# Sorting with payloads moved by predicated copies instead of arithmetic

## What was changed

An exchange no longer subtracts, multiplies by the mask and adds the difference to the payload halves (two subtractions, one product, one sum). The comparison is written to PSUM, ScalarE copies the payload's lower half aside (`vold`), and two predicated copies of VectorE move the upper half down and the saved half up. The payload has semaphores of its own: `s_vx` counts predicated copies, `s_vc` ScalarE's copies. After a transposition ScalarE, not VectorE, copies the payload out of PSUM. A merge's two sign multiplications become one. The zeros are written from SyncE's queue from a smaller tile that is read five times.

```diff
+            zt = ntab_d.rearrange("n f -> (n f)").rearrange("(z p k c) -> z p k c", p=ZP, c=ZR, k=ZC // ZR)
+            for z in range(NZ):
+                sp.dma_start(zt[z], zeros.unsqueeze(1).to_broadcast([ZP, ZC // ZR, ZR])).then_inc(s_z, 16)
...
+            for k in range(7, 1, -1):
+                ch(V.tensor_tensor(sgn[k], sgn[k], sgn[k - 1], ALU.mult))
+            ch(V.tensor_tensor(signs[:, 1:7], sgnp[:, 1:7], sgnp[:, 0:6], ALU.mult))
...
-                ch.note(V.tensor_tensor(m, ka, kb, ALU.is_gt))
-                ch.note(V.tensor_tensor(d, vb, va, ALU.subtract))
+                step, n = payload_at[k, m]
+                gt = bank(2 + step % 2)[:, 0:128].rearrange("p (n s) -> p n s", s=stride)
+                old = vold.rearrange("p (n s) -> p n s", s=stride)
+                ch.note(V.tensor_tensor(gt, ka, kb, ALU.is_gt))
                 ch.note(V.tensor_tensor(na, ka, kb, ALU.min))
-                dve.wait_ge(s_dve, ch.at - 1)
-                ch.note(V.tensor_tensor(d, d, m, ALU.mult))
                 ch.note(V.tensor_tensor(nb, ka, kb, ALU.max))
-                dve.wait_ge(s_dve, ch.at - 1)
-                ch.note(V.tensor_tensor(va, va, d, ALU.add))
-                ch(V.tensor_tensor(vb, vb, d, ALU.subtract))
+                dve.wait_ge(s_vc, step + 1)
+                dve.wait_ge(s_dve, ch.at - 2)
+                V.copy_predicated(va, gt.bitcast(I32), vb).then_inc(s_vx, 1)
+                dve.wait_ge(s_vx, n + 1)
+                V.copy_predicated(vb, gt.bitcast(I32), old).then_inc(s_vx, 1)
+                ch.join()
...
-                apply_sign(kbuf[at], k - 1)
-                apply_sign(kbuf[at], k)
+                apply_signs(kbuf[at], k)
...
-                    ch.note(V.tensor_copy(kT[bt], bank(0)[:, 0:SC]))
-                    ch(V.tensor_copy(vT, bank(1)[:, 0:SC]))
+                    ch(V.tensor_copy(kT[bt], bank(0)[:, 0:SC]))
...
+            for step, (k, m, n) in enumerate(SORT):                      # ScalarE
+                v, low = (vT, 8) if m > 7 else (vbuf, 0)
+                if k > 8 and m in (k - 1, 7):
+                    turns += 1
+                    act.wait_ge(s_xv, turns)
+                    A.copy(v, bank(1)[:, 0:SC]).then_inc(s_vl, 1)
+                    act.wait_ge(s_vl, turns)
+                elif n > 0:
+                    act.wait_ge(s_vx, n)
+                stride = 1 << (m - low)
+                A.copy(vold.rearrange("p (n s) -> p n s", s=stride),
+                       v.rearrange("p (n t s) -> p n t s", t=2, s=stride)[:, :, 0, :]).then_inc(s_vc, 1)
...
                     for c in range(2):                                   # TensorE
-                        T.transpose(ps[0][:, c, :], kk[:, c * P:(c + 1) * P], ident[:, :])
+                        ins = T.transpose(ps[0][:, c, :], kk[:, c * P:(c + 1) * P], ident[:, :])
+                    ins.then_inc(s_xp, 1)
+                    pe.wait_ge(s_vx, payload_at[i + 9, i + 8 if way == 0 else 7][1])
+                    for c in range(2):
                         ins = T.transpose(ps[1][:, c, :], vv[:, c * P:(c + 1) * P], ident[:, :])
-                    ins.then_inc(s_xp, 1)
+                    ins.then_inc(s_xv, 1)
```

More of the change, by code:

```diff
@@ L36 @@
 DROWS = P * DC
-ZP, ZC = 80, 5375
+ZP, ZC, ZR = 80, 5375, 1075
 NZ = N * DP // (ZP * ZC)
@@ L197, in gnn_kernel @@
         vT = flat[:, 5 * SC:6 * SC]
-        swapm = flat[:, 6 * SC:6 * SC + 128]
-        swapd = flat[:, 7 * SC:7 * SC + 128]
+        vold = flat[:, 6 * SC:6 * SC + 128]
+        signs = flat[:, 7 * SC:7 * SC + 9]
+        sgn7 = flat[:, 49 * SC:50 * SC]
         raws = [flat[:, (8 + i) * SC:(9 + i) * SC].bitcast(I32) for i in range(3)]
@@ L222, in gnn_kernel @@
         he = upper[:, XE * DE * D:(XE + 1) * DE * D].rearrange("p (n f) -> p n f", f=D)
-        zeros = upper[0:ZP, 0:ZC]
+        zeros = upper[0:ZP, 0:ZR]
         xd = [hr[:, w * DC:(w + 1) * DC, :] for w in range(2)]
@@ L256, in gnn_kernel @@
         s_srt = sem("s_srt")
+        s_vx = sem("s_vx")
+        s_vc = sem("s_vc")
+        s_xv = sem("s_xv")
+        s_vb = sem("s_vb")
+        s_vl = sem("s_vl")
         s_xp = sem("s_xp")
@@ L308, in gnn_kernel @@
         s_pace = sem("s_pace")
+        SORT = []
+        done = 0
+        for k in range(1, LOGN + 1):
+            for m in range(k - 1, 7, -1):
+                SORT.append((k, m, done + 2 * (k - 1 - m)))
+            done += 2 * max(k - 8, 0)
+            for m in range(min(k, 8) - 1, -1, -1):
+                SORT.append((k, m, done + 2 * (min(k, 8) - 1 - m)))
+            done += 2 * min(k, 8)
+        payload_at = {(k, m): (i, n) for i, (k, m, n) in enumerate(SORT)}
         block = ctx.enter_context(nc.Block())
@@ L371, in _ @@
             sp.dma_start(emb[:, :], edge_emb[:, :]).then_inc(s_cl, 16)
+            sp.wait_ge(s_zm, 1)
+            sp.dma_start(agg_d[1][0:GT, :], zeros[0:GT, 0:DP]).then_inc(s_z, 16)
+            zt = ntab_d.rearrange("n f -> (n f)").rearrange("(z p k c) -> z p k c", p=ZP, c=ZR, k=ZC // ZR)
+            for z in range(NZ):
+                sp.dma_start(zt[z], zeros.unsqueeze(1).to_broadcast([ZP, ZC // ZR, ZR])).then_inc(s_z, 16)
             sp.wait_ge(s_go, 1)
@@ L691, in dense @@
                         work()
-            dve.wait_ge(s_ld, 16 * 3)
-            ch.note(V.tensor_copy(kbuf[0], raws[0]))
-            ch.note(V.scalar_tensor_tensor(vbuf, raws[1], float(NREL), raws[2], ALU.mult, ALU.add))
             dve.wait_ge(s_const, 11)
@@ L699, in _, with exchange @@
                 ch.note(V.tensor_scalar(pbits[:, k:k + 1], pbits[:, 8:9], k, 1, ALU.logical_shift_right, ALU.bitwise_and))
+            ch.note(V.tensor_copy(sgn7, sgn[7]))
             ch.join()
-            ch(V.tensor_scalar(sgnp[:, 0:8], pbits[:, 0:8], -2.0, 1.0, ALU.mult, ALU.add))
-            def exchange(a_buf, b_buf, v, stride):
+            ch.note(V.tensor_scalar(sgnp[:, 0:8], pbits[:, 0:8], -2.0, 1.0, ALU.mult, ALU.add))
+            for k in range(7, 1, -1):
+                ch(V.tensor_tensor(sgn[k], sgn[k], sgn[k - 1], ALU.mult))
+            ch(V.tensor_tensor(signs[:, 1:7], sgnp[:, 1:7], sgnp[:, 0:6], ALU.mult))
+            dve.wait_ge(s_ld, 16 * 3)
+            ch(V.tensor_copy(kbuf[0], raws[0]))
+            V.scalar_tensor_tensor(vbuf, raws[1], float(NREL), raws[2], ALU.mult, ALU.add).then_inc(s_vb, 1)
+            def exchange(k, m, a_buf, b_buf, v, stride):
                 def halves(t):
@@ L711, in exchange, with apply_signs @@
                 va, vb = halves(v)
-                m = swapm.rearrange("p (n s) -> p n s", s=stride)
-                d = swapd.rearrange("p (n s) -> p n s", s=stride)
-                ch.note(V.tensor_tensor(m, ka, kb, ALU.is_gt))
-                ch.note(V.tensor_tensor(d, vb, va, ALU.subtract))
+                step, n = payload_at[k, m]
+                gt = bank(2 + step % 2)[:, 0:128].rearrange("p (n s) -> p n s", s=stride)
+                old = vold.rearrange("p (n s) -> p n s", s=stride)
+                ch.note(V.tensor_tensor(gt, ka, kb, ALU.is_gt))
                 ch.note(V.tensor_tensor(na, ka, kb, ALU.min))
-                dve.wait_ge(s_dve, ch.at - 1)
-                ch.note(V.tensor_tensor(d, d, m, ALU.mult))
                 ch.note(V.tensor_tensor(nb, ka, kb, ALU.max))
-                dve.wait_ge(s_dve, ch.at - 1)
-                ch.note(V.tensor_tensor(va, va, d, ALU.add))
-                ch(V.tensor_tensor(vb, vb, d, ALU.subtract))
-            def apply_sign(t, k):
-                if 1 <= k < 8:
-                    ch(V.tensor_tensor(t, t, sgn[k], ALU.mult))
-                elif 8 <= k < LOGN:
-                    ch(V.tensor_scalar(t, t, sgnp[:, k - 8:k - 7], None, ALU.mult))
+                dve.wait_ge(s_vc, step + 1)
[4 more added lines that the diff above has]
+                ch.join()
+            def apply_signs(t, k):
+                if k == 1:
+                    ch(V.tensor_tensor(t, t, sgn[1], ALU.mult))
+                elif k < 8:
+                    ch(V.tensor_tensor(t, t, sgn[k], ALU.mult))
+                elif k == 8:
+                    ch(V.scalar_tensor_tensor(t, t, sgnp[:, 0:1], sgn7, ALU.mult, ALU.mult))
+                elif k < LOGN:
+                    ch(V.tensor_scalar(t, t, signs[:, k - 8:k - 7], None, ALU.mult))
+                else:
+                    ch(V.tensor_scalar(t, t, sgnp[:, LOGN - 9:LOGN - 8], None, ALU.mult))
             at, hand = 0, 0
             for k in range(1, LOGN + 1):
-                apply_sign(kbuf[at], k - 1)
-                apply_sign(kbuf[at], k)
+                apply_signs(kbuf[at], k)
                 if k > 8:
@@ L739, in _ @@
                     bt = (k - 8) % 2
-                    ch.note(V.tensor_copy(kT[bt], bank(0)[:, 0:SC]))
-                    ch(V.tensor_copy(vT, bank(1)[:, 0:SC]))
+                    ch(V.tensor_copy(kT[bt], bank(0)[:, 0:SC]))
                     for m in range(k - 1, 7, -1):
```

(12 more changed lines are left out.)

## The program it belongs to

```python
def ref(agg, edge_emb, q_w, k_w, (head, tail), edge_type):   # 25000 edges, 50000 nodes x 128
    rel = edge_emb[edge_type]                                # 64 types
    for _ in range(3):
        h, t = agg[head], agg[tail]
        att = sum((h @ q_w) * tanh(rel * t @ k_w), axis=1)
        w = segment_softmax(att, head)
        agg = segment_sum(w[:, None] * rel * t, head) / max(count, 1)
        agg = agg / max(norm(agg), 1e-12)
        out = out + agg + entity_emb
```

## The kernel as it stood

| what | value |
|---|---|
| median of 3 runs | 2190.16 us (2186.81 to 2199.8) |
| the profiled execution | 2178.09 us, its span 2176.1 us |
| VectorE busy (DVE) | 1329.5 us, 61% of the span |
| GpSimd busy (POOL) | 1237.6 us, 57% |
| TensorE busy (PE) | 1093.8 us, 50% |
| ScalarE busy (ACT) | 801.7 us, 37% |
| 20 to 60 us: DVE, ACT, PE busy | 38.89, 1.55, 0.00 us of 40 |
| 180 to 220 us: DVE, ACT, PE busy | 35.33, 0.00, 3.35 us of 40 |
| granted TensorE clock, whole span | 0.692 |

### One profiled run, no edit

One profiled execution on the slowest core, in us unless ns is written; L12 is line 12 of the kernel. 1 busy time (PEld: TensorE's weight loads), 2 busy tenths in 40 slices (PEclk: granted clock), 3 DMA queues, 4 the chain that ended last, 5 costly groups with the idle time before them and its releaser, 6 DMA issues. The chain is left out here.

```text
span 2176.1 us, 22846 instructions
## 1 busy us (share of the span) xinstructions
PE 1093.8 (50%) x5076; PEld 894.0 (41%) x5076; DVE 1329.5 (61%) x5932; ACT 801.7 (37%) x2503; POOL 1237.6 (57%) x1218
## 2 busy tenths in 40 slices
PE   0010135445478555574404659868534579686420
PEld 0000123233366444473303447758523367576310
DVE  8888676577644666628805643573845552788870
ACT  0000056666633556416603321452823322524420
POOL 1000377776755777737777777600057676567776
PEclk9999985666565767655556876875767676755555
DMA  8800344554422433215425754511279996657771
GB/s 226 243 15 0 130 149 165 197 184 163 145 80 83 110 99 125 96 43 174 169 94 170 219 164 130 150 71 37 108 183 164 198 168 133 166 159 207 209 204 35
DMA packets 194444, 302.79 MB, mean 139 GB/s; under 512 B 31284, under 2 KB 113536, under 8 KB 189652
## 3 DMA queue, kind: packets, MB, share of 16 engines
q1 hardware_dynamic: 154460, 202.55, 28.6%
q0 software_dynamic: 38400, 72.99, 16.7%
q10 hardware_dynamic: 1448, 25.80, 4.3%
HBM read 175.78 MB, written 130.86 MB: 141 GB/s over the span
## 5 line engine op out<-in xcount | busy, mean ns | idle before, releaser
L550 POOL DMA_INDIRECT tr<-in_x_dram,tidx x200 | 202.4, 1012 | 353.2 <-DVEq L778 236.1
L1325 PE MATMUL ps<-rt,wr 128*125 128x128 f32 x1200 | 262.8, 392 | 264.1 <-DVE wr L935 153.9
L1325 PEld LDWEIGHTS ps<-rt,wr 128*125 128x125 f32 x1200 | 232.5, 290 | 287.5 <-DVE wr L935 171.1
L550 POOL DMA_INDIRECT tr<-agg_d,tidx x200 | 196.4, 982 | 258.2 <-issue 234.2
L1262 PE MATMUL ps<-ident,rt 128*128 128x128 f32 x600 | 131.4, 359 | 388.6 <-DVE rt L997 320.9
L1151 ACT ACTIVATE sqj<-ps,invc 125x128 bf16<-125x128 f32 x600 | 214.6, 384 | 289.8 <-PE ps L1325 289.6
L562 POOL DMA_INDIRECT out_dram<-rt,lidx x200 | 211.5, 1057 | 90.1 <-issue 60.3
L1262 PEld LDWEIGHTS ps<-ident,rt 128*128 128x128 f32 x600 | 93.2, 188 | 412.5 <-DVE rt L997 337.7
L562 POOL DMA_INDIRECT ntab_d<-rt,lidx x200 | 209.3, 1046 | 93.1 <-issue 59.6
L550 POOL DMA_INDIRECT xr<-in_x_dram,hidx x200 | 208.5, 1043 | 63.7 <-issue 63.1
L997 DVE TENSOR_TENSOR rt<-tr,relr 128x512 f32<-128x512 f32 x150 | 101.4, 689 | 232.0 <-ACT hr L1102 185.9
(11 more groups left out here) (222 smaller groups left out, 2164.9 us busy)
## 6 DMA issues: line engine op xcount, KB each, us to landing
agg_d<-rt SPq DMA_DIRECT2D x100, 258.0 KB, 2.4
xr<-agg_d SPq DMA_DIRECT2D x100, 258.0 KB, 3.7
relr<-rel_d SPq DMA_DIRECT2D x100, 256.0 KB, 4.6
ntab_d<-rt ACTq DMA_DIRECT2D x15, 1679.7 KB
rt<-in_x_dram SPq DMA_DIRECT2D x13, 1024.0 KB, 6.3
out_dram<-rt SPq DMA_DIRECT2D x13, 1024.0 KB, 4.1
acc_d<-xr SPq DMA_DIRECT2D x50, 258.0 KB, 3.3
rel_d<-relr SPq DMA_DIRECT2D x50, 256.0 KB, 3.3
```

Of the source, the lines that this page charges most:

```text
L550: G.indirect_dma_start(out=row, out_offset=None, in_=table[:, :], in_offset=bass.IndirectOffsetOnAxis(ap=idx[:, n:n + 1], axis=0)).then_in ...
L1325: ins = T.matmul(ps[B_T + j % 2][0:R, t, :], wr[:, (j % 2) * GT + t, 0:R], rt[:, j * GT + t, 0:D], start=True, stop=True)
```

## Timing with the edit

Faster: a run takes 2.7% less time than it did.

The changed kernel takes 2132.87 us, the median of 6 runs (2129.13 to 2145.74), against 2188.48 us for the kernel before, the median of its 6. The ratio is 0.9733 with a 95% interval of 0.9696 to 0.9769: 2.7% faster.

A forecast was written before the change was run, and what follows sets the result against it. The sort, with VectorE its only busy engine, was taken to hold back everything behind it; savings of 43 + 9 + 5 - 1 = 56 us take 2190 to 2134 us, with 2112 to 2164 expected eight times in ten.

The forecast's parts named there:

- The sum of 56 us: Whole kernel: 43 us from steps, 9 from handovers, 5 from signs, less 1 for building products; from 2190 to 2134 us.
- The sort stands alone at the front: Start of the kernel: GpSimd's first gather at 247 us waits for the sort, so its savings move everything behind forward equally.
- Two operations fewer and one dependent pair make a step of 1.12 us: Each sort exchange: five VectorE instructions, four at 0.20 us and one dependent at 0.32, where a step took 1.54 us.
- A predicated copy costs what another operation of its shape costs: VectorE's payload swap: a predicated copy assumed to cost the same as another 128x128 operation, which no row showed.
- The detour over ScalarE adds 0.06 us a step: Sort exchange: ScalarE's copy and two semaphores end near 0.6 us, about the key operations' length; 0.06 us a step added.
- The 43 us forecast for the steps: All 120 sort steps: 1.18 us each, 0.36 us less than before, together 43 us.
- The handovers give 9 us: 14 handovers: each loses VectorE's second copy, about 0.34 us, and some 0.3 us of idle time before the key copy.
- the signs 5: Merges of the sort: thirteen sign operations fewer at about 0.4 us each give 5 us.
- Building the sign products costs 1 us net: Sort preparation: products cost about 3 us, mostly while VectorE waits for inputs and GpSimd, so 1 us was charged.
- The zeros have time to spare and change nothing: Writes of zeros: over 100 us to spare, so no effect on the time was expected.
- Strongest way to slower: Sort steps: double-time predicated copies and an unhidden ScalarE detour make steps 1.8 us, 2208 us total; chance of slower 0.04.

## Afterwards

### Why the prediction came out right, point by point

The main cause of the 55.6 us is the shorter exchange. With the arithmetic swap of the payload put back alone, the first gather starts 41.2 us later (232.88 us instead of 191.66) and the ratio to the kernel before goes from 0.9733 to 0.9925 (2178.58 us against 2195.47 on the same chip). With ScalarE's copy of the old half given to VectorE instead, the gather starts 17.1 us later, so that copy is 17.1 of the 41.2. The other 24.1 are two things that no run parts: predicated copies in place of arithmetic, and a next comparison that no longer waits for the payload (by estimate up to 12 us). The remaining 14.3 us lie in the handovers, the signs and the start of the sort. They are read from the two timelines, with no run for each. (A handover is one transposition of keys and payload between the two layouts of the sort.)

The sum of 56 us met the measured 55.6 through terms that missed in both directions: the steps gave 6 us less than forecast, the handovers and signs 4 more, the start of the sort 2 more. That these cancel is luck.

- *The sort stands alone at the front, so its loss moves everything forward one for one.* Right as far as the runs resolve it. The gather started 55.5 us earlier and the medians differ by 55.6. In the changed kernel and five altered forms of it the gather's start ranged over 88 us, and the time less that start stayed within 19 us.
- *Two operations fewer and one dependent pair make a step of 1.12 us.* Right where an exchange is between places 4 or more apart, behind another exchange: 1.13 to 1.15 us.
- *A predicated copy costs what another operation of its shape costs.* This is the step that failed. It takes 0.29 to 0.30 us only when its output runs over at least four floats. In runs of one or two it takes 0.44, as measured on it alone, whatever was varied of data or mask. 42 of the 120 steps have distance 1 or 2 (15 + 14 within a partition, 7 + 6 across) and take 1.32 or 1.41 us, 0.23 more on average, 10 us in all. The Trainium skill, "SBUF — State Buffer", section "Door 1: The DMA port swizzle", says that SBUF has lines of 16 bytes and wants at least two accesses in each. Runs of one float, every other one, put two accesses in a line and so do runs of two floats; the measured copy is slow on both, and only on its output side, while strided data and a minimum's strided output cost nothing. So the measurements do not follow that rule here. The slow outputs do spread their 128 floats over twice as many such lines as the fast ones (64 against 32), but so does the minimum's at distance 1, at 0.29 us. Why the predicated output is slow stays open.
- *The detour over ScalarE adds 0.06 us a step, 7 us in all.* This term was too high: the detour adds nothing except in the 14 first steps behind a handover. The copy takes 299 ns, and it ends 0.18 us ahead of the start of the predicated copy that needs it (157.02 against 157.20). I had taken the middle between 267 and 480 ns, and 0.05 to 0.1 us for each of two semaphores. Measured, the copy lies near the lower end, and each semaphore cost 0.03 to 0.04 us: from the end of a predicated copy to ScalarE's start 0.04, and behind a handover from the end of ScalarE's copy to the predicated copy 0.03 (151.47 to 151.50). The 43 us forecast for the steps lose 10 us to the short runs, 2 us to a plain step of 1.135 in place of 1.12, and 1.5 us to those 14 steps, where VectorE does wait 0.1 us for ScalarE, and get back the 7 us: 37 measured.
- *The handovers give 9 us and the signs 5.* They gave 18 together, some 13 and 5. The signs came out as forecast and the handovers were sized too small. The seven handovers with no sign operation went from 2.34 to 1.27 us each, 1.07 less where 0.64 was taken. Timeline of the kernel before, such a handover:

```profile
222.48 0.29 DVE L722 TENSOR_TENSOR rt<-rt 128x128 f32<-128x128 f32 x1
222.87 0.18 PEld L1207 LDWEIGHTS ps<-ident,rt 128*128 128x128 f32 x1 [12.07 <-DVEq L745]
...
224.03 0.42 DVE L748 COPY rt<-ps 128x256 f32<-128x256 f32 x1 [1.26 <-PE ps L1208]
...
224.82 0.29 DVE L714 TENSOR_TENSOR rt<-rt 128x128 f32<-128x128 f32 x1
```

And of the changed kernel:

```profile
149.53 0.45 DVE L750 COPY_PREDICATED rt<-ps,rt 128x128 f32<-128x128 int32 x1
149.61 0.29 PEld L1251 LDWEIGHTS ps<-ident,rt 128*128 128x128 f32 x2 [7.68 <-DVEq L779]
...
150.34 0.42 DVE L782 COPY rt<-ps 128x256 f32<-128x256 f32 x1 [0.37 <-PE ps L1251]
150.77 0.37 ACT L1136 COPY rt<-ps 128x256 f32<-128x256 f32 x1 [1.87 <-PE ps L1255]
150.80 0.30 DVE L743 TENSOR_TENSOR ps<-rt 128x128 f32<-128x128 f32 x1
```

The transposition of the keys begins 0.08 us after VectorE has started its last payload copy, and does not wait for it. Before, one signal covered both, and the transposition began 0.39 us after the last operation's start. Separate semaphores for keys and payload let the handover overlap the payload's tail, which I had seen in the diff but not priced: 0.31 us. From there to the keys' copy it is 0.73 us instead of 1.16, 0.43 less where 0.3 was taken, and VectorE's second copy gave 0.33 as forecast.
- *Building the sign products costs 1 us net.* Instead the sort began 0.9 us earlier: the conversion of the keys takes 0.29 us and not 5.76, now that it runs after GpSimd's memset and not beside it. That GpSimd was what held it is not shown by a run.
- *The zeros have time to spare and change nothing.* Right for the kernel as changed: SyncE issues them until 103 us and the sort ends at 181 us. It missed what the move was needed for. With the zeros issued by ScalarE, in their new, finer pieces, the same kernel takes 2223.88 us, as ScalarE is held until 97.7 us and VectorE waits 87 us for its first copy. The trace of before already had it: ScalarE's first activity came at 49.7 us, with nothing that it waited for but issuing.
- *Strongest way to slower: a predicated copy of double length and a detour that no longer hides.* It did not come. A predicated copy was half as long again (0.44 us for 0.30), not double, and only in 42 of 120 steps; and the detour stayed hidden in all but the 14 steps behind a handover.

### What to carry to other kernels

When a chain of operations on one engine is the whole path, count the distances between starts, not durations, and ask which operation another engine can do inside the stretch that does not need its result: here three key operations of 0.6 us hid a copy of 0.3 us. Give data that travel separately a semaphore each; the early one then overlaps the late one's tail. Before handing latency-critical work to an engine, look at its queue: here an engine that issued large DMA writes was not free while it issued (ScalarE, for 38 us before, and for 90 us with the writes in finer pieces), though it showed no busy time.

### What the runs showed of the hardware that I had not expected

- A predicated copy of 128x128 floats takes 0.44 us when its output lies in separate runs of one or two floats, and 0.30 us when the runs have 4 or 64 floats or the output is in one piece. Its data's layout, the mask's values and the mask's place (PSUM or SBUF) made no difference, each varied alone. A minimum takes 0.29 us with either output.
- Issuing fifteen writes of 1679.7 KB held the issuing engine for 38.05 us with rows of 5375 floats on ScalarE's queue, for 89.60 us with five pieces of 1075 floats in place of each row, and for 95.16 us in that form on SyncE's queue. The last of these writes moved near 120 us in the first two and near 123 us in the third, though in the finer form they began at 8 us instead of 12. So the finer pieces more than doubled the hold and lengthened the transfer by a few us of over 100.
- On VectorE, the copy of the old half, 128x128 floats within SBUF, moved the next operation by 0.13 us, where an operation on two inputs moved it by 0.20.
